# A recommendation tower: 122 weight columns in the pair products, two turns moved forward, and the last tile's layers in other PSUM banks

## What was changed

The products load 122 columns of weights: the last five slots of the fourth sample are left out, and the picks take 26 rows of a block rather than 27. The turn of tile 1's last group moves from behind tile 0's products to their middle, beside the turn before it. The layers of the last tile use the product banks and a turn bank, and `h1` has two buffers; layer 1 is split into a dense part and a pairs part. Tile 3's dense part runs ahead of layer 2 of tile 2, its pairs part between layers 2 and 3 of tile 2. The two pieces of tile 3 that ScalarE sent are now sent by GpSimd.

```diff
+GM = (SB - 1) * SP_ + NS - 1
...
-ACT_PIECES = PIECES[3:5]
-POOL_PIECES = PIECES[5:8]
+POOL_PIECES = PIECES[3:8]
...
-    return {0: [(1, 2)], 1: [(2, 0)], 2: [(3, 0)]}.get(t, [])
+    return {0: [(1, 2), (1, 3)], 1: [(2, 0)], 2: [(3, 0)]}.get(t, [])
...
-    return {0: ([(1, 3)], [], []), 1: ([(2, 1)], [(2, 2)], [(2, 3)]), 2: ([(3, 1)], [(3, 2)], [(3, 3)])} \
+    return {1: ([(2, 1)], [(2, 2)], [(2, 3)]), 2: ([(3, 1)], [(3, 2)], [(3, 3)])}.get(t, ([], [], []))
...
+        def h1_bank(t, half):
+            return (gram_ps[2], gram_ps[0])[half] if t == NT - 1 else h1_ps[half]
+        def h2_sums(t, m):
+            return ((gram_ps[1], h1_ps[1]) if t == NT - 1 else (h2_ps, h1_ps[0]))[m][:, 0:P]
+        def y_sums(t):
+            return turn_ps[0][0:1, 0:P] if t == NT - 1 else h2_ps[0:1, P:2 * P]
...
-                if t == NT - 1:
-                    act.wait_ge(picked_v, NT * NQ)
-                    act.wait_ge(picked_a, NT * NQ)
-                    act.wait_ge(h1_summed, 2 * (NT - 2))
-                    for piece in ACT_PIECES:
-                        send_piece(nc.scalar, t, piece, flattened[t])
...
-                        last = nc.tensor.matmul(gram_ps[m % NB][:, k * SB * (NS - 1):(k + 1) * SB * (NS - 1)],
-                                                cols[:, b:b + SB, :], cols[:, b:b + SB, 1:NS], start=True, stop=True)
+                        last = nc.tensor.matmul(gram_ps[m % NB][0:GM, k * SB * (NS - 1):(k + 1) * SB * (NS - 1)],
+                                                cols[:, b:b + SB, :].rearrange("p s j -> p (s j)")[:, 0:GM],
+                                                cols[:, b:b + SB, 1:NS], start=True, stop=True)
...
+                elif t == NT - 1:
+                    pe.wait_ge(picked_v, NT * NQ)
+                    pe.wait_ge(picked_a, NT * NQ)
...
             def layer_2(t):
                 pe.wait_ge(h1_stored_a, t + 1)
-                if t >= 1:
+                if t == NT - 1:
+                    pe.wait_ge(h1_stored_v, t)
+                elif t >= 1:
                     pe.wait_ge(y_stored, t)
...
                 if t >= 1:
-                    layer_1(t - 1, 0)
-                    layer_1(t - 1, 1)
+                    layer_1(t - 1)
                 for at in first:
                     turn_group(*at)
+                if t == NT - 1:
+                    layer_1_dense(t, 0)
+                    layer_1_dense(t, 1)
                 if t >= 1:
                     layer_2(t - 1)
                 for at in second:
                     turn_group(*at)
-                if t >= 1:
+                if 1 <= t < NT - 1:
                     layer_3(t - 1)
-            layer_1(NT - 1, 0)
-            layer_1(NT - 1, 1)
+            layer_1_pairs(NT - 1, 0)
+            layer_1_pairs(NT - 1, 1)
+            layer_3(NT - 2)
             layer_2(NT - 1)
             layer_3(NT - 1)
```

More of the change, by code:

```diff
@@ L59, in middle_groups @@
 def middle_groups(t):
-    return {0: [(1, 2)], 1: [(2, 0)], 2: [(3, 0)]}.get(t, [])
+    return {0: [(1, 2), (1, 3)], 1: [(2, 0)], 2: [(3, 0)]}.get(t, [])
 def late_groups(t):
-    return {0: ([(1, 3)], [], []), 1: ([(2, 1)], [(2, 2)], [(2, 3)]), 2: ([(3, 1)], [(3, 2)], [(3, 3)])} \
-        .get(t, ([], [], []))
+    return {1: ([(2, 1)], [(2, 2)], [(2, 3)]), 2: ([(3, 1)], [(3, 2)], [(3, 3)])}.get(t, ([], [], []))
 def pair_rows():
@@ L100, in dlrm_tower @@
         cols = sb("cols", [P, B, SP_])
-        gram = [sb("gram0", [NS, NS - 1, P]), sb("gram1", [NS, NS - 1, P])]
+        gram = [sb("gram0", [NS - 1, NS - 1, P]), sb("gram1", [NS - 1, NS - 1, P])]
         pairs = [sb("pairs0", [P, NC, P]), sb("pairs1", [P, NC, P])]
@@ L109, in dlrm_tower @@
         b2s = sb("b2s", [P, K2])
-        h1 = sb("h1", [P, K1, P])
+        h1 = sb("h1", [P, 2, K1, P])
         h2 = sb("h2", [P, K2, P])
@@ L170, in dlrm_tower @@
         FLAT = [(len(PIECES) - (len(POOL_PIECES) if t == NT - 1 else 0)) * 16 for t in range(NT)]
-        def h2_sums(m):
-            return (h2_ps, h1_ps[0])[m][:, 0:P]
+        def h1_bank(t, half):
[4 more added lines that the diff above has]
+            return turn_ps[0][0:1, 0:P] if t == NT - 1 else h2_ps[0:1, P:2 * P]
         def loads_of(k):
@@ L181, in pick_blocks @@
             for s in quadrants:
-                src = gram_ps[(t * NQ + q) % NB][SP_ * s:SP_ * s + NS, 0:GB * SB * (NS - 1)] \
+                src = gram_ps[(t * NQ + q) % NB][SP_ * s:SP_ * s + NS - 1, 0:GB * SB * (NS - 1)] \
                     .rearrange("p (k s j) -> p k s j", k=GB, s=SB)[:, :, s, :]
@@ L218, in flatten @@
                 for piece in PIECES:
-                    if t < NT - 1 or piece not in ACT_PIECES + POOL_PIECES:
+                    if t < NT - 1 or piece not in POOL_PIECES:
                         send_piece(sp, t, piece, flattened[t])
@@ L283, in store_layers @@
                 for k in range(KH, K1):
-                    last = nc.vector.tensor_scalar(h1[:, k, :], h1_ps[1][:, (k - KH) * P:(k - KH + 1) * P],
+                    last = nc.vector.tensor_scalar(h1[:, t % 2, k, :], h1_bank(t, 1)[:, (k - KH) * P:(k - KH + 1) * P],
                                                    b1s[:, k:k + 1], 0.0, ALU.add, ALU.max)
@@ L287, in store_layers @@
                 dve.wait_ge(h2_summed, 2 * t + 2)
-                nc.vector.tensor_scalar(h2[:, 1, :], h2_sums(1), b2s[:, 1:2], 0.0, ALU.add, ALU.max) \
+                nc.vector.tensor_scalar(h2[:, 1, :], h2_sums(t, 1), b2s[:, 1:2], 0.0, ALU.add, ALU.max) \
                     .then_inc(h2_stored_v, 1)
@@ L371, in store_h1 @@
                 for k in range(KH):
-                    last = nc.scalar.activation(h1[:, k, :], h1_ps[0][:, k * P:(k + 1) * P], ACT.Relu,
+                    last = nc.scalar.activation(h1[:, t % 2, k, :], h1_bank(t, 0)[:, k * P:(k + 1) * P], ACT.Relu,
                                                 bias=b1s[:, k:k + 1])
@@ L377, in store_h2 @@
                 act.wait_ge(h2_summed, 2 * t + 1)
-                nc.scalar.activation(h2[:, 0, :], h2_sums(0), ACT.Relu, bias=b2s[:, 0:1]).then_inc(h2_stored_a, 1)
+                nc.scalar.activation(h2[:, 0, :], h2_sums(t, 0), ACT.Relu, bias=b2s[:, 0:1]).then_inc(h2_stored_a, 1)
             def store_y(t):
                 act.wait_ge(y_summed, t + 1)
-                nc.scalar.copy(y[0:1, t * P:(t + 1) * P], h2_ps[0:1, P:2 * P]).then_inc(y_stored, 1)
+                nc.scalar.copy(y[0:1, t * P:(t + 1) * P], y_sums(t)).then_inc(y_stored, 1)
             round_table(0)
@@ L418, in _ @@
                     store_group(*at)
-                if t >= 1:
+                if 1 <= t < NT - 1:
                     store_y(t - 1)
             store_h1(NT - 1)
+            store_y(NT - 2)
             store_h2(NT - 1)
@@ L471, in multiply, with h1_sums, layer_1_dense @@
                         b = t * P + (q * GB + k) * SB
-                        last = nc.tensor.matmul(gram_ps[m % NB][:, k * SB * (NS - 1):(k + 1) * SB * (NS - 1)],
-                                                cols[:, b:b + SB, :], cols[:, b:b + SB, 1:NS], start=True, stop=True)
+                        last = nc.tensor.matmul(gram_ps[m % NB][0:GM, k * SB * (NS - 1):(k + 1) * SB * (NS - 1)],
+                                                cols[:, b:b + SB, :].rearrange("p s j -> p (s j)")[:, 0:GM],
+                                                cols[:, b:b + SB, 1:NS], start=True, stop=True)
                     last.then_inc(multiplied, 1)
-            def h1_sums(k):
-                return h1_ps[k // KH][:, k % KH * P:(k % KH + 1) * P]
-            def layer_1(t, half):
+            def h1_sums(t, k):
+                return h1_bank(t, k // KH)[:, k % KH * P:(k % KH + 1) * P]
+            def layer_1_dense(t, half):
                 if t == 0:
                     pe.wait_ge(w1_summed, 1)
+                elif t == NT - 1:
+                    pe.wait_ge(picked_v, NT * NQ)
+                    pe.wait_ge(picked_a, NT * NQ)
                 else:
@@ L485, in layer_1, with layer_1_pairs @@
                         pe.wait_ge(h2_stored_v, t)
-                mine = range(KH * half, KH * half + KH)
-                for k in mine:
-                    nc.tensor.matmul(h1_sums(k), w1s[:, k * P:(k + 1) * P], dense[:, t * P:(t + 1) * P],
+                for k in range(KH * half, KH * half + KH):
+                    nc.tensor.matmul(h1_sums(t, k), w1s[:, k * P:(k + 1) * P], dense[:, t * P:(t + 1) * P],
                                      start=k % KH == 0, stop=False, skip_group_check=True)
+            def layer_1_pairs(t, half):
                 if t == 0:
@@ L496, in layer_1 @@
                     n = CHUNK_ROWS[c]
-                    for k in mine:
-                        last = nc.tensor.matmul(h1_sums(k), w1p[0:n, c, k * P:(k + 1) * P], pairs[t % 2][0:n, c, :],
+                    for k in range(KH * half, KH * half + KH):
+                        last = nc.tensor.matmul(h1_sums(t, k), w1p[0:n, c, k * P:(k + 1) * P], pairs[t % 2][0:n, c, :],
```

(14 more changed lines are left out.)

## What the kernel has to compute

```python
e = jnp.stack([tbl_0[ids[:, 0]], ..., tbl_25[ids[:, 25]]], axis=1)
combined = jnp.concatenate([dense_features[:, None, :], sparse_features], axis=1)   # 27 x 128
interactions = jnp.einsum('bnd,bmd->bnm', combined, combined)
interactions_flat = interactions[:, _TRIU_I, _TRIU_J]                               # 351 pairs
z = jnp.concatenate([dense_features, interactions_flat], axis=1)
h = jnp.concatenate([z, r_dense_features], axis=1)
h = jnp.maximum(h @ W_top1 + b_top1, 0.0)      # 607 -> 512
h = jnp.maximum(h @ W_top2 + b_top2, 0.0)      # 512 -> 256
y = h @ W_top3                                 # 256 -> 1
```

## Where the time went without the edit

| what | us |
|---|---|
| median of 3 runs (lowest to highest) | 119.95 (119.4 to 120.36) |
| the profiled execution: its time, its span | 119.93, 118.1 |
| TensorE matmuls busy over the span | 104.5 (89%) |
| VectorE, ScalarE, GpSimd busy | 73.6, 74.7, 71.5 |
| last picks of tile 3 end | 103.1 |
| layer 1 of tile 2 on TensorE | 102.08 to 105.84 |
| layer 2 of tile 2 (TensorE idle for 0.38 before it) | 106.22 to 108.27 |
| layer 3 of tile 2 | 108.81 to 109.41 |
| layer 1 of tile 3 | 109.34 to 113.17 |
| layer 2 of tile 3 | 113.01 to 115.03 |
| layer 3 of tile 3 | 115.57 to 116.18 |

### Its profile

The page is one execution under the profiler, slowest core; times in us unless marked ns, Lnnn a source line. Parts: engine busy times, 40 slices in busy tenths (PEclk is TensorE's granted clock), DMA queues, the critical chain, the costliest instruction groups (busy, mean ns, idle before and its releaser), DMA issues. The chain is left out here.

```text
span 118.1 us, 2015 instructions
## 1 busy us (share of the span) xinstructions
PE 104.5 (89%) x688; PEld 87.1 (74%) x688; DVE 73.6 (62%) x161; ACT 74.7 (63%) x147; POOL 71.5 (61%) x74
## 2 busy tenths in 40 slices
PE   0089989899998998997996999999999999988992
PEld 0056566576765774766995999979999889987990
DVE  5497999998999999970866765115670338711021
ACT  4263579669898695945897798265983458721210
POOL 2777787877777777877777777677677000050000
PEclk9999999999999999999999999999999999999999
DMA  2898748366477489912212322322123100020000
GB/s 49 217 304 315 236 95 245 91 223 226 93 249 197 145 278 374 285 54 57 54 44 72 90 64 72 82 74 70 44 64 88 49 5 0 6 54 13 0 0 1
DMA packets 8027, 13.81 MB, mean 117 GB/s; under 512 B 2769, under 2 KB 5073, under 8 KB 8018
## 3 DMA queue, kind: packets, MB, share of 16 engines
q1 hardware_dynamic: 5819, 9.41, 25.0%
q0 software_dynamic: 2144, 4.24, 14.0%
q10 hardware_dynamic: 55, 0.05, 0.2%
HBM read 12.90 MB, written 0.00 MB: 109 GB/s over the span
## 5 line engine op out<-in xcount | busy, mean ns | idle before, releaser
L252 POOL DMA_INDIRECT rows<-tbl,index x64 | 69.2, 1081 | 20.7 <-issue 19.2
L441 PE MATMUL h_ps<-hot,table_hi 128*128 128x512 f32 x80 | 34.0, 442 | 7.9 <-DVE hot L304 7.9
L304 DVE TENSOR_SCALAR hot<-hot_id,row_no 128x512 fp32r<-128x512 int16 x70 | 32.2, 495 | 4.6 <-DMA hot_id<-hot_ids 1.7
L186 DVE COPY gram<-gram_ps 27x104 f32<-27x104 f32 x64 | 23.4, 366 | 14.9 <-PE gram_ps L472 11.9
L472 PE MATMUL gram_ps<-cols 128*128 128x104 f32 x256 | 30.0, 275 | 2.1 <-ACT cols L329 1.2
L472 PEld LDWEIGHTS gram_ps<-cols 128*128 128x128 f32 x256 | 29.1, 192 | 3.1 <-ACT cols L329 2.2
L441 PE MATMUL h_ps<-hot,table_lo 128*128 128x512 f32 x80 | 30.8, 399 | 0.0
L441 PEld LDWEIGHTS h_ps<-hot,table_hi 128*128 128x128 f32 x80 | 15.7, 198 | 19.7 <-issue 7.7
L186 ACT COPY gram<-gram_ps 27x104 f32<-27x104 f32 x64 | 23.9, 373 | 7.2 <-PE gram_ps L472 4.0
L345 ACT CAST table_hi<-table 128x512 fp32r<-128x512 f32 x20 | 11.5, 619 | 13.4 <-DMA table<-tbl 8.5
L441 PEld LDWEIGHTS h_ps<-hot,table_lo 128*128 128x128 f32 x80 | 15.2, 191 | 2.2 <-DVE table_lo L269 0.6
(11 more groups left out here) (23 smaller groups left out, 38.8 us busy)
## 6 DMA issues: line engine op xcount, KB each, us to landing
table<-tbl SPq DMA_DIRECT2D x9, 512.0 KB, 5.1
hot_id<-hot_ids SPq DMA_DIRECT2D x10, 128.0 KB, 3.8
rows<-tbl,index POOLq DMA_INDIRECT x64, 4.2
w1p<-w_pairs SPq DMA_DIRECT2D x1, 768.0 KB, 8.0
table<-tbl SPq DMA_DIRECT2D x2, 256.0 KB, 3.8
w1d<-w_dense SPq DMA_DIRECT2D x1, 512.0 KB, 6.0
w2s<-w SPq DMA_DIRECT2D x1, 512.0 KB, 8.0
dense<-dense_t SPq DMA_DIRECT2D x1, 256.0 KB, 6.8
```

Of the source, the lines that this page charges most:

```text
L186: last = copy(dst, src)
L252: pool.indirect_dma_start(rows[:, t, n, :], None, tables[f], bass.IndirectOffsetOnAxis(index[:, t, f:f + 1], 0)) \
L304: nc.vector.tensor_scalar(hot[:, c, :], hot_id[:, k % NL, :], row_no[:, c:c + 1], None, ALU.is_equal).then_inc(hot_ready_v, 1)
L441: last = nc.tensor.matmul(h1_ps[k % 2][:], (table_hi, table_lo)[part][:, k % 2, c * D:(c + 1) * D], hot[:, c, :], start=n == 0, stop=n == ...
```

## Forecast, written ahead of the run

TensorE was taken to bound the kernel from tile 0's products to the last layer. The terms 0.6 + 0.33 + 0.8 gave 1.7 us off, so 118.2 us, with a range of 117.3 to 119.4 us.

## Measured

Change in run time: -1.6%.

| | before | after |
|---|---|---|
| median of 6 runs, us (lowest to highest) | 119.80 (119.40 to 120.40) | 117.59 (117.39 to 118.14) |
| the profiled execution's span, us | 118.1 | 115.7 |
| matmuls busy over the span, us | 104.5 | 102.9 |

The ratio is 0.9835, with a 95% interval of 0.9811 to 0.9859: the change makes the kernel faster by 2.0 us (1.7 to 2.3; the two medians alone differ by 2.2). The granted clock was 1.0 in both profiled executions.

A forecast was written before the change was run, and what follows sets the result against it.

The forecast's parts named there:

- 0.6 us for the front: Up to tile 3's last turn: of some 2 us that TensorE gains, only about 0.6 us reach the end.
- 0.33 for tile 3's products: Tile 3's products: its part of the 1.3 us from shorter weight loads, 0.33 us.
- 0.8 for the end: Last layers of tiles 2 and 3: waits of 0.9 us go, less 0.1 for the last layer 2, 0.8 us.
- 0.38 us ahead of layer 2: TensorE's idle time ahead of layer 2, counted with the 0.54 us gap as 0.9 us gained.
- 0.54 ahead of layer 3: TensorE's gap of 0.54 us ahead of layer 3 is filled by tile 3's products.
- 0.1 for the last layer 2: The last layer 2 now waits for both halves, a loss of 0.1 us.
- The columns: Products' weight loads, 128 to 122 columns: 5.2 ns each, 1.3 us over 256 passes, 0.33 us of it in tile 3.
- GpSimd's gathers cap the front: Tile 3's last turn: GpSimd, not sped up, issues its last gather until 91.46 us, so about 0.6 of 2 us count.
- the last gather lands near 92.7 us: Tile 3's last turn: rows estimated to land near 92.7 us, between 91.46 and 93.35 us.
- TensorE would reach the last turn some 2 us earlier: Tile 3's last turn: shorter loads and the moved turn together bring TensorE there at about 91.3 us.
- the 1.15 us behind tile 0's products: Moving the turn of tile 1's last group removes TensorE's 1.15 us wait for ScalarE's copy.
- The way to the other side: GpSimd's five pieces of tile 3 land over 7 us after the picks; kernel ends at 120.3 us; slower by over 1%: 0.07.

## Looking back

### Why the prediction was right, and where its sizes were off

The kernel got faster by 2.0 us where 1.7 were forecast, and at 117.59 us lies within the forecast range of 117.3 to 119.4.

**The main cause** is the end: from the first pass of tile 2's layer 1 to tile 3's layer 3 it takes 12.16 us instead of 13.49. With the new layers and transfers alone, at 128 columns and the old place of the turn, the kernel was 1.1 us (0.7 to 1.6) faster and its end took the same 12.16 us. In the traces the end is 1.33 of 1.91 us; tile 3's products give 0.31 and the stretch from tile 0's first product to tile 3's, called the front here, 0.27.

The total came close partly by luck: the forecast's terms were 0.6 us for the front, 0.33 for tile 3's products and 0.8 for the end, and 0.3 us too much at the front stood against 0.5 too little at the end.

- **The end was mis-sized: 0.8 us forecast, 1.33 measured.** The forecast added up TensorE's idle times on the matmul rows (0.38 us ahead of layer 2, 0.54 ahead of layer 3) and took off 0.1 for the last layer 2. But a matmul's end is modelled, and so is an idle time that is counted from it. The rows before, 96 to 119 us, tell it better by their starts and by the weight loads:

```profile
104.34 1.50 PE L498 MATMUL h_ps<-pairs,w1p 128*128 128x128 f32 x12
...
106.22 1.86 PEld L511 LDWEIGHTS h_ps<-h,w2s 128*128 128x128 f32 x16 [0.57 <-ACT h L372]
106.22 2.05 PE L511 MATMUL h_ps<-h,w2s 128*128 128x128 f32 x16 [0.38 <-ACT h L372]
...
108.78 0.33 PEld L520 LDWEIGHTS h_ps<-h,w3s 128*1 128x1 f32 x4 [0.70 <-ACT h L378]
...
109.34 0.52 PEld L488 LDWEIGHTS h_ps<-dense,w1s 128*128 128x128 f32 x4 [0.22 <-issue]
```

  From start to start, the last twelve passes of tile 2's layer 1 took 1.88 us (104.34 to 106.22) and take 1.34 in the changed kernel (103.28 to 104.62); layer 2 of tile 2 took 2.59 (106.22 to 108.81) and takes 1.79 (105.52 to 107.31). That is 0.54 + 0.80 = 1.34 us, the measured 1.33. The 0.1 hardly came: the last layer 2 takes 2.58 us up to layer 3 instead of 2.56. The weight loads' idle times say nearly the same: they add up to 0.57 + 0.70 + 0.22 = 1.49 us, of which the changed kernel keeps 0.22, so 1.27 us are gone. The Trainium skill, in "Perfetto Trace Analysis", section "Tensor Engine Instruction (MATMUL, LD_WEIGHTS)", says that the end of a TensorE instruction is estimated from its size and not observed; these rows agree.
- **Which part of the end.** Moving the two transfers from ScalarE to GpSimd, alone, brought 0.58 us of it in the trace (0.7, 0.4 to 1.0, in the time); the forecast had 0.38 for this. Weaving tile 3's layer 1 between the layers of tile 2 brings the rest.
- **The columns were right: 0.33 us forecast for tile 3's products, 0.31 measured** (7.22 to 6.91). The load of 122 columns takes 187 ns against 192 for 128. The Trainium skill, in "TensorE: Matmul & The Clock Gate", section "LDWEIGHTS (loading the stationary operand)", gives the load's time in ns as its columns divided by 1.2, whatever the number of rows. By that page six columns less are an estimated 5.0 ns, and the trace agrees with 5; the whole load of 128 columns would be 107 ns by it, and the trace's record is 192.
- **That GpSimd's gathers cap the front was right, its size wasn't: 0.6 us forecast, 0.27 measured.** The forecast guessed that the last gather lands near 92.7 us. In the changed kernel its rows land 2.56 us after the gather starts, and in two other traces 2.59 and 2.65. Laid on the gather of before, which starts at 90.52 us, that is 93.08 to 93.17 us, and the turn began at 93.35: it had only some 0.2 us to spare. With 128 columns back in the changed kernel the front stayed at 39.70 us, and without the last four gathers it fell from 39.66 to 38.82. So 192 of the 256 shortened passes and the moved turn mostly buy waiting time.
- **That TensorE would reach the last turn some 2 us earlier was wrong: it was 1.1 us**, as the run without the last four gathers shows, where this turn waits for nothing (37.43 us after the first product, 38.53 before). The forecast counted the 1.15 us behind tile 0's products as removed and no new wait in their place. But then TensorE waited 1.06 us for tile 0's flattened pairs, and with the turn put back it was ready for the last turn only 0.1 us later. The forecast time didn't suffer, as the last gather came later still.
- **The way to the other side didn't come.** GpSimd's five pieces were feared to land over 7 us after the picks. They were issued by 105.22 us, each landed 1.7 to 1.9 us after its issue, so by 107.1 us at the latest, and tile 3's pairs part of layer 1 began at 107.31 us, 5.3 us after the picks' end at 102.02 (the timeline's last copies, 98.67 + 3.35), with no wait.

What stays open: 122 columns and the moved turn alone were 0.9 us (0.6 to 1.1) faster in time, but only 0.42 us in the stages of the trace, so how the 2.0 us divide between the end and the rest is sure to a few tenths only. By the times alone (1.1 against 0.9 us) the end isn't clearly the larger part; that rests on the traces, one execution of each kernel. Also open is how often a gather beside the products collides with VectorE: one lost 0.55 us with the turn put back and one 0.08 us with 128 columns in the changed kernel, and in the other six traces none did.

### What to carry to other kernels

Before counting what a faster engine gains, find the second chain that runs beside it (here gathers issued one by one) and the moment at which it delivers: the gain ends there, however much shorter the first one gets. When a wait is removed, look for the next one behind it. Gaps between dependent layers at the end of a kernel are best counted from start to start or on the weight loads, and filled with independent work in banks of its own. Keep transfers off an engine that the next layer waits for.

### What the hardware showed unexpectedly

A gather whose issue begins while VectorE runs an operation on two operands takes longer, by about what is left of that operation. With the turn put back, VectorE's addition (62.61 us, 0.70 us long) began 0.02 us before the gather's issue, and that took 1.49 us instead of 0.94. In the table lookups of the same trace a subtraction of 1.22 us that began 0.62 us before a gather's issue went with 1.51 us, and one of 1.21 us that began 0.14 us before it with 1.99 us; gathers there beside other VectorE work alone took up to 1.15. In the changed kernel the same addition begins later within a gather's issue (columns as before):

```profile
62.60 0.94 POOL L259 DMA_INDIRECT rows<-tbl,index  x1 [0.30 <-issue]
62.97 0.69 DVE L326 TENSOR_TENSOR w1s<-w1d 128x512 f32<-128x512 f32 x1
```

Here it starts 0.37 us after the gather's and costs it nothing. The Trainium skill, in "SBUF — State Buffer", section "Who interferes with whom", says that a two-input operation with both inputs in SBUF contends with GpSimd's reads, and that the order of issue decides who waits; the two traces agree. No run moved such an operation to test it. As the gathers form the chain that gates the last turn, what one of them loses can arrive at the end: with the turn put back the last gather started 0.53 us later than in the changed kernel, and tile 3's products 0.62 us later, both counted from the first product.
